# A routed feed-forward kernel whose group loop is turned by half an iteration

### Which function is being tuned?

```python
xln = ln(x, ln1_w, ln1_b)
att_out = sigmoid(xln @ Wr) * (xln @ Wv) @ Wo       # r, v, then Wo
rwkv_state = xln @ Ws
x = x + att_out
h = ln(x, ln2_w, ln2_b)
conf = sigmoid(h @ [conf_rwkv, conf_trans])          # three experts
bids = conf * capital_shares * sigmoid(h @ w_diff) + h @ W_aff
winners = argmax(bids)                               # one expert for each row
hr = square(relu(h @ K[e])); out_rwkv = hr @ V[e]    # experts 0 and 1
out_trans = (h @ W1) * sigmoid(rwkv_state @ W2) @ W3 # expert 2
return x + out[winner] * conf_win / (conf_win + 1e-6)
```

### What was edited?

TensorE computes r and v of group k+1 in iteration k, ahead of Wo of group k; the other engines' lists are turned with it. The transposes of x for group k+3 close the iteration. Bids go to bank 5, which the routing uses, and not to bank 3. Rows of x have five buffers, not four; the buffers of some raw weights move. The products for the slot biases move from iteration 1 to iteration 2, and to bank 6. The two stores of first weight halves are issued one after each of two loads of x, not together. The last group's routing and the numbers of the late slots are spread over more slots.

```diff
-X_BUFS = 4
+X_BUFS = 5
 # ffn_a_sync
         if s and g == X_BUFS + 1:
             store(0, 2, s.k_lo)
+        if s and g == X_BUFS + 2:
             store(1, 6, s.k_lo)
 # routing_tensor
     def bids(g):
         pe.wait_ge(f["hlo"], 2 * g + 2)
-        if g < NG - 1:
-            pe.wait_ge(f["gv"], 2 * (g + 1) + 1)
+        if g:
+            pe.wait_ge(f["posr"], g)
...
-                mm = pe.matmul(bids_bank(b, g), b.Wb[:, c], b.hT[p][:, c], ...)
+                mm = pe.matmul(b.bank(5), b.Wb[:, c], b.hT[p][:, c], ...)
 # ffn_a_tensor
+    rv(0, 0, 2)
+    transpose_z(pe, b, f, 1)
+    rv(0, 2, 4)
+    if s:
+        setup_bids()
     for k in range(NG):
-        rv(k, 0, 2)
         if k >= 2:
             r.bidT(k - 2)
-        rv(k, 2, 3)
-        if s and k == 0:
-            setup_bids()
-        if k + 1 < NG:
-            transpose_z(pe, b, f, k + 1)
-        rv(k, 3, 4)
+        if s and k == 2:
+            setup_slots()
+        if k == 0:
+            rv(1, 0, 2)
+            transpose_z(pe, b, f, 2)
+            rv(1, 2, 4)
+        elif k + 1 < NG:
+            rv(k + 1, 0, 4)
+        else:
+            Wo(k)
         if k >= 2:
             r.prefix(k - 2)
         if k:
             r.T2(k - 1)
-        Wo(k)
-        if k == NG - 1:
-            slot.sT(0, 0)
-            slot.sT(0, 1)
+        if k + 1 < NG:
+            Wo(k)
         if k:
             r.bids(k - 1)
-        if s and k == 1:
-            setup_slots()
+        if k + 3 < NG:
+            transpose_z(pe, b, f, k + 3)
+    slot.sT(0, 0)
+    slot.sT(0, 1)
 # ffn_a_vector
+    row_stats(dve, b, f, n, 2)
+    z_lo(1)
     for k in range(NG):
-        if k + 2 < NG:
-            row_stats(dve, b, f, n, k + 2)
         gv(k, 0)
-        if k >= 2:
-            r.bid_sum(k - 2)
-            r.gates(k - 2)
-            r.win(k - 2)
-        if k + 1 < NG:
-            z_lo(k + 1)
-        if k >= 2:
-            r.rank(k - 2)
-        if k:
-            r.residual(k - 1)
         gv(k, 1)
         g_lo(k)
+        if k >= 2:
+            r.bid_sum(k - 2)
+        if s and k == 2:
+            dve.wait_ge(s.kb_mm, 1)
+            ...
+        if k + 2 < NG:
+            z_lo(k + 2)
+        if k + 3 < NG:
+            row_stats(dve, b, f, n, k + 3)
+        if k >= 2:
+            r.gates(k - 2)
+            r.win(k - 2)
+        if k:
+            r.residual(k - 1)
+        if k == NG - 1:
+            x2(k)
+        if k >= 2:
+            r.rank(k - 2)
         if k:
             r.h_lo(k - 1)
-        x2(k)
         if k < NG - 1:
+            x2(k)
             stats2(k)
-        if s and k == 1:
-            dve.wait_ge(s.kb_mm, 1)
-            ...
 # ffn_b_tensor
     slot.K(0, 1)
+    slot.K(1, 0)
     r.prefix(last - 1)
-    r.T2(last)
-    slot.K(1, 0)
     slot.K(1, 1)
-    r.bids(last)
     slot.sT(2, 0)
-    slot.V(0)
-    r.bidT(last)
     slot.sT(2, 1)
+    r.T2(last, (0,))
+    slot.V(0)
+    r.T2(last, (1,))
     slot.K(2, 0)
+    r.bids(last)
     slot.K(2, 1)
-    r.prefix(last)
     slot.sT(3, 0)
     slot.sT(3, 1)
     slot.V(1)
-    for j in range(3, NSLOT):
+    r.bidT(last)
+    slot.K(3, 0)
+    slot.K(3, 1)
+    slot.sT(4, 0)
+    slot.sT(4, 1)
+    r.prefix(last)
+    slot.V(2)
+    for j in range(4, NSLOT):
```

More of the change, by code:

```diff
@@ L121, in at @@
             return nc.alloc_sbuf_tensor_at(name, [P, *shape], dt, offset=base + 4 * word)
-        b.x = [at(f"x_rows{i}", w, [GT, C]) for i, w in enumerate((0, 1024, 5632, 4608))]
+        b.x = [at(f"x_rows{i}", w, [GT, C]) for i, w in enumerate((0, 1024, 5632, 4608, 23056))]
         b.bd = at("bids_columns", 2048, [GROUP])
@@ L152, in build_kernel, with in_rows @@
         b.sg = at("state_gate", 23056, [2, SLOT])
-        b.o = [at(f"slot_out{i}", 18960 + 512 * i, [ST, C]) for i in range(2)]
-        b.srow = [sb(f"slot_row{i}", [P, ST, Z1 - C]) for i in range(2)]
+        b.o = [at(f"slot_out{i}", w, [ST, C]) for i, w in enumerate((23568, 19472))]
+        b.srow, rows_at_word = [], []
+        for i in range(2):
+            rows_at_word.append((nc.sbuf_base + 31) // 32 * 32)
+            b.srow.append(sb(f"slot_row{i}", [P, ST, Z1 - C]))
+        def in_rows(name, i, word, shape):
+            assert word + int(np.prod(shape)) <= ST * (Z1 - C), name
+            return nc.alloc_sbuf_tensor_at(name, [P, *shape], F32, offset=rows_at_word[i] + 4 * word)
+        b.raw_sf = in_rows("raw_w_s_w_2", 0, 0, [CC, C])
+        b.trif, b.maskf = in_rows("tri_f32", 1, 0, [2, P]), in_rows("mask_f32", 1, 2 * P, [P])
+        b.raw_bid = in_rows("raw_w_bid", 1, 3 * P, [CC, BIDS])
         b.ax = [at(f"attn_x{i}", 512 * i, [ST, C]) for i in range(AX_BUFS)]
@@ L228, in build_kernel @@
                  "x2", "st2", "rs2", "z2", "T2", "hhi", "hlo", "bid", "bd", "bidT", "b7", "conf", "e", "pref",
-                 "posr", "rowz", "res", "link", "plink", "early", "flag",
+                 "posr", "rowz", "res", "link", "plink", "early", "padi", "flag",
                  "sT", "shi", "slo", "Ks", "relu", "sig", "hrhi", "sq", "hrlo", "Vs", "orow")
@@ L425, in more @@
     def more(g):
-        sp.wait_ge(f["res"], g - X_BUFS + 1)
-        sp.wait_ge(f["rowz"], g - X_BUFS + 1)
+        if g >= X_BUFS:
+            sp.wait_ge(f["res"], g - X_BUFS + 1)
+            sp.wait_ge(f["rowz"], g - X_BUFS + 1)
         sp.dma_start(b.x[g % X_BUFS][:], xg[g]).then_inc(f["x_in"][g % X_BUFS], 16)
@@ L444, in ffn_a_sync @@
         sp.dma_start(b.raw_a[:], w_qkv).then_inc(s.a, 16)
-    for g in range(X_BUFS, NG):
+    for g in range(X_BUFS if s else X_BUFS - 1, NG):
         more(g)
@@ L456, in transpose_z @@
     pe.wait_ge(f["z"], g + 1)
-    if g >= 3:
-        pe.wait_ge(f["hlo"], 2 * (g - 2))
+    if g == 3:
+        pe.wait_ge(f["zlo"], 2 * g)
+    elif g > 3:
+        pe.wait_ge(f["hlo"], 2 * (g - 3))
     for c in columns:
@@ L465, in turned_bank, with T2 @@
 def turned_bank(b, g, c):
-    return b.bank((7, 0)[c] if g == NG - 1 else c)
-def bids_bank(b, g):
-    return b.bank(7 if g == NG - 1 else 3)
+    return b.bank(5 if g == NG - 1 else c)
 def routing_tensor(pe, b, f, s):
     r = Named()
[L478 to L485, removed]
+    def T2(g, columns=range(CC)):
+        if 0 in columns:
+            pe.wait_ge(f["z2"], g + 1)
+        for c in columns:
+            if g == NG - 1:
+                if c == 0:
+                    pe.wait_ge(f["posr"], g)
+                else:
+                    pe.wait_ge(f["hlo"], 2 * g + 1)
+            elif c == 0 and g + 4 <= NG:
+                pe.wait_ge(f["zlo"], 2 * (g + 4))
+            elif c == 0:
                 pe.wait_ge(f["hlo"], 2 * g)
-        for c in range(CC):
             for t in range(GT):
@@ L493, in bids @@
         pe.wait_ge(f["hlo"], 2 * g + 2)
-        if g < NG - 1:
-            pe.wait_ge(f["gv"], 2 * (g + 1) + 1)
+        if g:
+            pe.wait_ge(f["posr"], g)
+        elif s:
+            pe.wait_ge(s.st_raw, 1)
         for c in range(CC):
             for p in range(2):
-                mm = pe.matmul(bids_bank(b, g), b.Wb[:, c], b.hT[p][:, c], start=(c == 0 and p == 0), stop=(c == 1 and p == 1))
+                mm = pe.matmul(b.bank(5), b.Wb[:, c], b.hT[p][:, c], start=(c == 0 and p == 0), stop=(c == 1 and p == 1))
         mm.then_inc(f["bid"], 1)
@@ L502, in bidT @@
         pe.wait_ge(f["bd"], g + 1)
[L503 to L506, removed]
         for t in range(GT):
@@ L534, in rv @@
                     pe.wait_ge(f["gv"], 2 * g)
-            if n == 1 and g >= 2:
-                pe.wait_ge(f["bd"], g - 1)
             if a and g == 0 and n == 1:
@@ L549, in Wo @@
             pe.wait_ge(f["x2"], 2 * g)
+        if s and g == 2:
+            pe.wait_ge(s.kb, 1)
         for t in range(GT):
@@ L593, in setup_slots @@
         pe.wait_ge(s.st_raw, 1)
+        pe.wait_ge(f["x2"], 4)
         for e in range(2):
@@ L597, in setup_slots @@
                 raw = b.raw_kx[e][1] if h < HC // 2 else b.raw_k[:, e]
-                column(pe, b.bank(5), e * HC + h, lambda c: raw[:, c], h % (HC // 2) * P, b.ln[:, 3])
+                column(pe, b.bank(6), e * HC + h, lambda c: raw[:, c], h % (HC // 2) * P, b.ln[:, 3])
         pe.wait_ge(s.w1, 16)
         for fc in range(CC):
-            column(pe, b.bank(5), 2 * HC + fc, lambda c: b.raw_w1[:, c], fc * P, b.ln[:, 3])
+            column(pe, b.bank(6), 2 * HC + fc, lambda c: b.raw_w1[:, c], fc * P, b.ln[:, 3])
         for fc in range(CC):
-            mm = column(pe, b.bank(5), 2 * HC + CC + fc, lambda c: b.raw_sf[:, c], fc * P, b.ln[:, 1])
+            mm = column(pe, b.bank(6), 2 * HC + CC + fc, lambda c: b.raw_sf[:, c], fc * P, b.ln[:, 1])
         mm.then_inc(s.kb_mm, 1)
@@ L649, in ffn_b_tensor @@
     slot.K(0, 1)
+    slot.K(1, 0)
     r.prefix(last - 1)
-    r.T2(last)
-    slot.K(1, 0)
     slot.K(1, 1)
-    r.bids(last)
-    slot.sT(2, 0)
-    slot.V(0)
-    r.bidT(last)
-    slot.sT(2, 1)
-    slot.K(2, 0)
+    slot.sT(2, 0)
+    slot.sT(2, 1)
+    r.T2(last, (0,))
```

(181 more changed lines are left out.)

7 lines of the change are left out of this document (1 added, 6 removed).

### Where does the old version spend its time?

How to read it: one execution, slowest core, us unless ns; L and a number is a source line. 1 busy time by engine, 2 the same in 40 slices (tenths; PEclk the granted TensorE clock), 3 DMA queues, 4 the chain that set the end, 5 groups by cost and what they waited for, 6 DMA issues and landing times.

```text
span 1130.4 us, 20294 instructions
## 1 busy us (share of the span) xinstructions
PE 935.5 (83%) x6490; PEld 869.6 (77%) x6490; DVE 730.4 (65%) x1870; ACT 585.9 (52%) x1279; POOL 534.8 (47%) x656
## 2 busy tenths in 40 slices
PE   7887565789869998688998898778687798799996
PEld 6876554689869998687987787667576798799986
DVE  5547688777745566366775667677767777556653
ACT  5536553455546554245654555655545645555553
POOL 3325474567565666380222001245534575666564
PEclk8868676799989999989999999978778899899999
DMA  6313322556445554130111122122226265545542
GB/s 235 132 57 119 123 94 87 194 169 206 132 151 170 163 162 124 61 89 10 39 57 57 38 76 94 38 85 84 80 107 220 99 206 150 188 150 155 150 131 67
DMA packets 72830, 134.18 MB, mean 119 GB/s; under 512 B 7406, under 2 KB 54382, under 8 KB 72560
## 3 DMA queue, kind: packets, MB, share of 16 engines
q0 software_dynamic: 19232, 73.75, 19.3%
q1 hardware_dynamic: 53488, 59.02, 17.1%
HBM read 89.42 MB, written 44.64 MB: 119 GB/s over the span
## 4 chain that ended last, share of the span: by engine, by line
PE 18%; DVE 18%; issue 8%; ACT 6%; POOL 6%; POOLq 2%; DMA 1%; SPq 0%; DVEq 0%; ACTq 0%
PE bank L419 7%; PE banks4to L419 6%; PE banks4to L1906 3%; DVE state_gate L1393 2%; DVE pT_lo L2196 1%; ACT p L2066 1%; PE bank L1918 1%; DVE chunk_max L2186 1%; POOL hr_lo L1579 1%; POOL out_x L1586 1%; POOL attn_x L2294 1%; POOLq L1617 1%; DVE bn_parts L1291 1%; ACT relu L966 1%; DVE relu_squared L1381 1%
## 5 line engine op out<-in xcount | busy, mean ns | idle before, releaser
L1579 POOL TENSOR_TENSOR hr_lo<-relu_squared,hr_hi 128x512 fp32r<-128x512 f32 (+1 forms) x144 | 178.4, 1255 | 100.4 <-ACT hr_hi L992 58.3
L419 PE MATMUL bank<-v_hi,hr_hi 128*128 x544 | 159.8, 294 | 22.4 <-POOL hr_lo L1579 19.9
L419 PE MATMUL bank<-v_lo,hr_hi 128*128 x544 | 156.4, 287 | 0.0
L419 PE MATMUL bank<-v_hi,hr_lo 128*128 x544 | 156.3, 287 | 0.0
L1381 DVE TENSOR_TENSOR relu_squared<-relu 128x512 f32<-128x512 f32 (+1 forms) x108 | 97.7, 914 | 61.7 <-ACT relu L966 29.6
L419 PEld LDWEIGHTS bank<-v_hi,hr_hi 128*128 128x128 f32 x544 | 106.0, 195 | 26.1 <-issue 26.0
L992 ACT CAST hr_hi<-relu_squared 128x512 fp32r<-128x512 f32 (+1 forms) x36 | 21.5, 597 | 177.3 <-DVE relu_squared L1395 177.3
L419 PEld LDWEIGHTS bank<-v_hi,hr_lo 128*128 128x128 f32 x544 | 105.9, 195 | 0.0
L419 PEld LDWEIGHTS bank<-v_lo,hr_hi 128*128 128x128 f32 x544 | 105.9, 195 | 0.0
L1372 DVE TENSOR_TENSOR slot_zT_lo<-banks4to,slot_zT_hi 128x512 fp32r<-128x512 f32 (+1 forms) x66 | 40.8, 653 | 97.0 <-ACT slot_zT_hi L950 93.8
L1515 POOL DMA_INDIRECT routed_rows<-out_rows,row_index x64 | 67.4, 1053 | 57.4 <-DVE row_index L1140 39.7
(11 more groups left out here) (339 smaller groups left out, 3209.4 us busy)
## 6 DMA issues: line engine op xcount, KB each, us to landing
kx_hi<-first_product_halves POOLq DMA_DIRECT2D x36, 512.0 KB
kx_lo<-first_product_halves POOLq DMA_DIRECT2D x36, 512.0 KB
slot_z<-routed_rows SPq DMA_DIRECT2D x60, 256.0 KB
slot_row<-routed_rows SPq DMA_DIRECT2D x30, 258.0 KB
attn_x<-x_after_ffn SPq DMA_DIRECT2D x16, 256.0 KB, 2.8
attn_out<-x_after_ffn SPq DMA_DIRECT2D x16, 256.0 KB, 2.8
x_after_attention<-attn_out SPq DMA_DIRECT2D x16, 256.0 KB, 2.1
x_rows<-x_after_attention SPq DMA_DIRECT2D x8, 512.0 KB, 4.3
```

The costliest lines, as they stand in the source:

```text
L419: mm = pe.matmul(outv, w(pw), m(pm), start=(n_first and k == 0), stop=(n_last and k == 2))
L1579: pool.tensor_tensor(b.hr[j % 2][1][:, 2 * q:2 * q + 2, 0:m], b.sq[n % 2][:, :, 0:m], b.hr[j % 2][0][:, 2 * q:2 * q + 2, 0:m].bitcast(F32) ...
```

### How fast was the old version?

| what | before |
|---|---|
| time, median of 3 runs | 1134.25 us (1125.7 to 1138.84) |
| time of the profiled execution, its span | 1132.04 us, 1130.4 us |
| busy: TensorE, VectorE, ScalarE, GpSimd | 935.5, 730.4, 585.9, 534.8 us |
| 60 to 84 us (first group loop): TensorE, VectorE busy, granted clock | 19.84, 12.18 us, 0.64 |
| 108 to 132 us (first group loop) | 12.41, 16.55 us, 0.71 |
| 796 to 820 us (second group loop) | 16.90, 18.43 us, 0.71 |
| 868 to 892 us (first slots of the second half) | 18.82, 17.41 us, 0.86 |
| 252 to 276 us (slots of the first half) | 24.00, 20.20 us, 1.00 |

### What was predicted before the run?

The prediction took a ring of waits, with VectorE fullest, to bound both group loops. Gains of 24 (turn), 5 (rows of x), 5 (slot biases) and 2 us (slots) summed to 36 us: 1098 us, range 1074 to 1124.

### What happened to the run time?

Run time went down by 5.3%.

The changed kernel took 1073.62 us (median of 4 runs, 1070.41 to 1074.94) against 1133.49 us before; the ratio is 0.9473, 95% interval 0.9413 to 0.9533.

What follows compares the result with a forecast made beforehand.

Steps and rivals of the forecast that it cites:

- a ring of waits: Both group loops: engines waiting on each other set the time, VectorE the fullest; a second-loop group takes 20.34 us.
- the chain of counts, prefix, transposes, Wo and sum: Group loops: after the turn this chain stays, but runs beside VectorE's winner confidence, residual, rank and h_lo.
- 1.5 to 2 us of the 3.65 us wait stay: Second-loop group: of VectorE's 1.89 and 1.76 us waits for Wo's halves, 1.5 to 2 us was expected to remain.
- 2 us a group: Group loops: expected gain of the turn per group, over six full groups 12 us in each loop.
- 16.7 us is the floor of a turned group: Second-loop group: VectorE's own instructions and short links, 16.7 of 20.34 us, which the change neither removes nor shortens.
- 12 us were forecast: Second group loop: gain from the turn, about 2 us a group over six full groups.
- 12 us of turn: First group loop: gain from the turned order, about 2 us a group over six full groups.
- 5 us for rows of x: First loop: fifth x buffer and split stores remove the 4.98 us wait for rows queued behind weight stores.
- 5 us for the slot biases: First loop: 5 of the 16 us waits around the slot biases go; the biases still cost TensorE their products.
- where 2 us were forecast: Slots: thinner routing in the first slots gains 1 us in each half.
- slower would come by the biases and by counts that TensorE meets ahead of Wo: Both loops: these stall 1 to 2 us a group, time near 1150 us; slower by over 1% given 0.08.

### Why was the prediction wrong?

The main cause of the 60 us: with r and v of the next group ahead of Wo, VectorE has its own work to do whenever TensorE is busy with something VectorE needs, and TensorE, which no longer stops ahead of Wo, does Wo at the full clock in 13 of the 16 groups of both loops. VectorE's waits for Wo, 3.65 us in a group of the second loop before, are 0 after, and a group with all its work falls from 20.4 to 15.5 us, which is what VectorE's instructions (14.7 us) and the links between them take.

**That a ring of waits between the engines bounds the group loops, and that VectorE is its fullest member: right.** VectorE is busy for 93% of four groups of the second loop after (56.12 of 60.12 us).

**That the turn hides the chain of counts, prefix, transposes, Wo and sum behind residual, rank and h_lo: right, and shown.** With the sum of Wo put ahead of those three on VectorE, the kernel took 1110.8 us in place of 1073.6 us; in a group of the second loop about 2.3 us of that was waiting for Wo, and 1.5 to 2.0 us came from h_lo, which this made late for the bids. When Wo was put back ahead of r and v on TensorE alone, the kernel took 1129.7 us, and 1125.6 us when the queue that this blocked on ScalarE was cleared too. So VectorE's new order needs TensorE's, and TensorE's without the sum in its new place on VectorE keeps only 23 us of the 60. A kernel with TensorE's new order and VectorE's whole old list was not run.

**That 1.5 to 2 us of the 3.65 us wait stay, as Wo's first half needs about 2.5 us and TensorE still pauses: this step failed.** It was why 2 us a group were forecast, and a group with all its work gained 4.9 us. The step took Wo's length from the kernel before. There TensorE had stood still for 2.2 and 1.8 us just ahead of it, and its 24 products ran at the lower of the two levels, 1.2 GHz, 0.21 us apart: 5.1 us. After the turn no idle time lies between r and Wo. Its products start 0.12 us apart, half of Wo takes 1.4 us, and the transposes ahead of it take 1.06 us in place of 1.94: all of it fits under VectorE's work. That TensorE still pauses came true, 1.87 us ahead of r, and in a group with all its work the clock still fell after it (granted 0.89, against 0.75 before); but it was about eight products of r and v that ran slowly then, 0.43 us apart, and VectorE does not wait for them. The Trainium skill, TensorE: Matmul & The Clock Gate, section Loop structure matters more than you think, says that the loop nest decides whether products stay at the full rate. For Wo the two traces agree, with the same 24 products at 5.1 and at 2.9 us. Had Wo stayed long, the forecast wait would have been there and some more: with Wo computed twice the turned kernel waits 2.1 to 3.0 us in a group of the second loop and takes 1095.5 us. One group of the first loop shows it in the changed kernel itself: there TensorE stopped for 2.80 us ahead of the prefix, Wo ran 0.21 us apart, and VectorE waited 0.61 and 1.41 us for it. That the 1095.5 us lie near the forecast 1098 us is in part luck, as other terms of the sum were off too. In the old order the clock by itself, kept up with throwaway products, gave 28 us (1105.5 us).

So both are needed for the size. The changed kernel is 31.9 us faster than the old order with the clock kept up (1105.5 to 1073.6 us); in the turned order the shorter Wo is worth about 22 us (1095.5 to 1073.6 us). The 31.9 us hold the small parts of the change too, which no run separated.

**That 16.7 us is the floor of a turned group: too high.** The difference between 20.34 and 3.65 us counted as work a wait of 0.6 us for the confidences, which is gone, and took VectorE's busy time as fixed, which fell from 15.3 to 14.7 us in a group with all its work. Such a group takes 15.5 us.

**The sum by terms.** For the second loop 12 us were forecast and the traces show 31.1 us, of which up to 1.9 us only moved behind the end of the loop; this is the miss. For the first loop 12 us of turn, 5 us for rows of x and 5 us for the slot biases were forecast, 22 us, and 21.7 us came (up to 1.9 us of it moved likewise). That this fits is luck, as the shares were others: the wait of 4.98 us for x is gone, the slot biases gave 1.4 us and not 5 (14.68 us of waiting in place of 16.1), and the turn the rest, by subtraction some 13 to 15 us. That loop gains less than the second. One reason shows: its first sum comes 6.6 us later (36.8 us from the start, 30.2 before), where in the second loop it is 3.7 us (15.9 us after the loop's first product of r, 12.3 before), since r and v of a second group now run ahead of the first Wo. That the splitting of weights, which VectorE also does there, is another was not tested. The slots gave 4.8 us where 2 us were forecast, though they took over that moved work.

**That slower would come by the biases and by counts that TensorE meets ahead of Wo: it did not.** The biases' wait did not grow (14.68 us, 16.1 us before), and the prefix, which needs the counts, stood right behind r and v with no idle time before it in most groups. It was held up by 0.83 us in the first group of the second loop that has one, and by 2.80 us in the group of the first loop above.

### What carries over to other kernels?

Where a loop over several engines is bound by a ring of waits, price the new order with each engine's instruction times as the new order leaves them: here a pause that went ahead of TensorE's products also changed the time of these products, from 5.1 to 2.9 us. Put an independent block of the next iteration on TensorE where the fullest engine is preparing the inputs of the dependent one, and put the fullest engine's independent work opposite the dependent one; here VectorE's list alone gave 4 to 5 us of the 60. Look also for small instructions queued behind a long wait on a third engine: one 0.2 us sigmoid behind a wait of 7.95 us held VectorE up for 4.8 us a group. But look at the next wait before you count on the gain: with the sigmoid moved ahead the whole kernel took only about 4 us less, as VectorE then waited for TensorE in the same place.

### What did the runs show of the hardware?

- TensorE ran Wo at the lower level behind pauses of 0.9, 2.2 and 1.8 us in a group of 20.4 us (granted clock 0.75). With one pause of 1.87 us, ahead of r, in a group of 15.5 us it ran Wo at the full clock, but about eight products of r and v behind that pause at the lower level (granted 0.89). In two lighter groups with the same pause no product of r and v ran slowly (granted 1.00). In one group of the first loop, with a pause of 2.80 us shortly ahead of Wo, Wo ran at the lower level again.
- Throwaway products were worth their place here: 15 a group in pauses that were there anyway raised the granted clock over four groups of the second loop from 0.75 to 1.00 and took 2.4% off the kernel before, without any other change.
